# Relation products in four bands of 32 partitions, and silu through tanh, in a graph network on one core

**Profiler page.** One profiled execution on the slowest core, in us unless ns is written; L12 is line 12 of the kernel. 1 busy time (PEld: TensorE's weight loads), 2 busy tenths in 40 slices (PEclk: granted clock), 3 DMA queues, 4 the chain that ended last, 5 costly groups with the idle time before them and its releaser, 6 DMA issues. The chain is left out here.

```text
span 7858.7 us, 85701 instructions
## 1 busy us (share of the span) xinstructions
PE 4639.5 (59%) x24487; PEld 4110.7 (52%) x24487; DVE 5422.7 (69%) x14125; ACT 872.5 (11%) x2697; POOL 4933.2 (63%) x5168
## 2 busy tenths in 40 slices
PE   0444444666663566665566666866566587666665
PEld 0433443555552455555465555655555566555554
DVE  4333334677777899998799999447777654777776
ACT  0333331000000000000000000110000011000001
POOL 0777773777772777775677776047777502777770
PEclk8666666677776677777667776977777798777777
DMA  1444443666662444444344444356666535666661
GB/s 53 155 153 159 159 151 96 208 211 210 211 214 58 145 148 148 148 147 113 122 146 151 154 147 128 123 187 215 215 212 210 169 104 168 207 216 215 216 196 49
DMA packets 396868, 1264.54 MB, mean 161 GB/s; under 512 B 121861, under 2 KB 175679, under 8 KB 310015
## 3 DMA queue, kind: packets, MB, share of 16 engines
q1 hardware_dynamic: 195086, 766.00, 26.6%
q0 software_dynamic: 201328, 493.18, 22.0%
HBM read 1085.24 MB, written 173.47 MB: 160 GB/s over the span
## 5 line engine op out<-in xcount | busy, mean ns | idle before, releaser
L686 POOL DMA_INDIRECT gathered_rows<-table_l,gather_index x4176 | 4090.6, 980 | 1982.5 <-issue 1243.5
L1197 PE MATMUL ps<-weighted_rows,onehot 128*128 128x136 f32 (+2 forms) x8320 | 1748.4, 380 | 1500.7 <-DVE acc L1054 1498.7
L1197 PEld LDWEIGHTS ps<-weighted_rows,onehot 128*128 128x128 f32 x8320 | 1542.6, 274 | 1666.2 <-DVE acc L1054 908.0
L1164 PE MATMUL ps<-dst_side,onehot_t 128*128 x8320 | 1602.0, 355 | 140.2 <-issue 95.7
L1164 PEld LDWEIGHTS ps<-dst_side,onehot_t 128*128 128x128 f32 x8320 | 1467.1, 264 | 171.1 <-issue 99.0
L1054 DVE TENSOR_TENSOR acc<-acc,ps 128x136 f32 (+2 forms) x4160 | 1185.9, 285 | 107.8 <-PE ps L1197 7.2
L957 DVE TENSOR_TENSOR products<-gathered_rows,ps 128x512 f32<-128x512 f32 x836 | 564.8, 676 | 525.5 <-issue 240.2
L768 DVE TENSOR_TENSOR acc<-acc,ps 128x128 f32 x832 | 238.7, 287 | 695.7 <-PE ps L805 673.8
L977 DVE TENSOR_REDUCE scores<-products 128x16 f32<-128x512 f32 (+2 forms) x1040 | 709.2, 682 | 13.4
L686 POOL DMA_INDIRECT weights<-table_l,gather_index x612 | 579.5, 947 | 186.4 <-issue 173.3
L805 PE MATMUL ps<-gathered_rows,onehot 128*128 128x128 f32 x1664 | 340.5, 369 | 583.6 <-ACT gathered_rows L744 582.1
(11 more groups left out here) (286 smaller groups left out, 4660.1 us busy)
## 6 DMA issues: line engine op xcount, KB each, us to landing
onehot_t<-onehots_turned SPq DMA_DIRECT2D x260, 1024.0 KB
onehot<-onehots SPq DMA_DIRECT2D x260, 1024.0 KB, 5.1
gathered_rows<-table_l,gather_index POOLq DMA_INDIRECT x4176, 2.7
onehots<-onehot SPq DMA_DIRECT2D x52, 1024.0 KB, 6.9
onehots_turned<-onehot_t SPq DMA_DIRECT2D x52, 1024.0 KB, 4.3
table_l<-gathered_rows SPq DMA_DIRECT2D x50, 1024.0 KB, 4.4
segment_flags_sb<-segment_flags SPq DMA_DIRECT2D x1300, 8.2 KB
onehot<-type_mask_rows SPq DMA_DIRECT2D x50, 256.0 KB, 5.2
```

The source lines that it names most:

```text
L686: pool.indirect_dma_start(out=home(v, t // GC)[:, t % GC, :], out_offset=None, in_=table, in_offset=bass.IndirectOffsetOnAxis(ap=e.idx[:, ...
L1164: ins = nc.tensor.matmul(ps[:, BZ + k, g * P:(g + 1) * P], e.ohT[:, u, t * P:(t + 1) * P], kRows[:, bass.ds(bs[t % 8], D)], start=True, st ...
L1197: ins = nc.tensor.matmul(ps[:, BP + n % 4, 256 * g:256 * g + PW], e.oh[:, u, t, :], exvT[:, t, :], start=True, stop=True)
```

**Starting point.**

- time, median of 3: 7860.27 us (7859.96 to 7861.72)
- the profiled execution: 7860.48 us, span 7858.7 us
- TensorE, share of the span: 59%
- VectorE: 69%
- ScalarE: 11%
- GpSimd (edge gathers, by far the most): 63%
- mean granted clock of TensorE: 0.736
- relation products (L1897), first and last start: 4952.2 and 6604.4 us, 400 records
- finished layer, clamp (L2044), a full batch: 0.68 us, 14 in all
- the same, sum with 1 (L2047), a full batch: 0.42 us
- the same, reciprocal (L2048), a full batch: 3.35 us, 14 in all
- ScalarE table load, exp or sqrt: 1.28 us each

**Computes.**

```python
def typed_linear(x, types, W):            # y = x @ W[type]
    out = jnp.zeros((x.shape[0], W.shape[-1]), x.dtype)
    for t in range(W.shape[0]):
        out = out + jnp.where((types == t)[:, None], x @ W[t], 0.0)
    return out

def rel_apply(h, etype, W):               # per head, per relation: a 16 x 16 matrix
    out = jnp.zeros_like(h)
    for r in range(W.shape[1]):
        out = out + jnp.where((etype == r)[:, None, None], jnp.einsum('ehi,hio->eho', h, W[:, r]), 0.0)
    return out

def gt_layer(x, src, dst, ntype, etype, Wk, Wq, Wv, Wa, pri, Watt, Wmsg, skip, g, b):
    k, q, v = (typed_linear(x, ntype, W).reshape(n, H, HS) for W in (Wk, Wq, Wv))
    kw = rel_apply(k[src], etype, Watt)
    a = (kw * q[dst]).sum(-1) * pri[:, etype].T / SQRT_D
    alpha = ...                           # softmax of a over the edges of each dst
    m = rel_apply(v[src], etype, Wmsg)
    agg = jax.ops.segment_sum(alpha[..., None] * m, dst, num_segments=n)
    out = jax.nn.silu(typed_linear(agg.reshape(n, HID), ntype, Wa))
    al = jax.nn.sigmoid(skip[ntype])[:, None]
    out = out * al + x * (1.0 - al)
    return layernorm(out) * g + b
```

**Change tried.** Each head's 16 x 16 matrix touches only its own 16 rows, so two heads share a band of 32. The weights of a relation are held as four bands of 32 rows and 32 columns (packed: 512 columns of SBUF in place of 2,048). In place of four products of 128 rows and 512 columns for a block there are eight of 32 rows and 256 columns: for key and for value, one in each band. Each band writes a PSUM bank of its own, so two copies out of PSUM take two banks each, in runs of 32 values, and the table keeps its layout. The query product moves to another PSUM bank: bank 2 in the first stage, the key's and value's own bank 1 in the middle stage, where the copy of key and value now waits for the query. Silu is computed as 0.5 y (1 + tanh(y / 2)): ScalarE reads y from PSUM with Tanh, and VectorE's clamp, sum and reciprocal over the batch go away.

```diff
--- before.py
+++ after.py
@@ -1637,6 +1637,8 @@
 
 
 KW, WA, BD = 0, 3072, 4096
+BANDS = 4
+BAND = P // BANDS
 FIRSTS = [0, 2, 5, 9, 13, 17, 21, NB]
 NBATCH = len(FIRSTS) - 1
 PARTS = 4
@@ -1669,12 +1671,13 @@
 
 def relation_weights(nc, A, e, eng, S, layer):
 
-    bd = e.wts[:, BD:BD + 2048].rearrange("p (m r o) -> p m r o", m=2, r=RELS)
+    bd = e.wts[:, BD:BD + 2 * RELS * BAND].rearrange("p (m r o) -> p m r o", m=2, r=RELS)
     if layer == 0:
         eng.wait_ge(S["bd_zero"], 1)
     for m, name in enumerate(("Watt", "Wmsg")):
         for h in range(L3H):
-            eng.dma_start(bd[h * HS3:(h + 1) * HS3, m, :, h * HS3:(h + 1) * HS3],
+            at = h * HS3 % BAND
+            eng.dma_start(bd[h * HS3:(h + 1) * HS3, m, :, at:at + HS3],
                           A[f"L3_gnn_{name}"][layer, h].rearrange("r i o -> i r o")).then_inc(S["rw"], 16)
     eng.dma_start(e.small[:, 320:320 + RELS], A["L3_gnn_pri"][layer].unsqueeze(1).to_broadcast([L3H, HS3, RELS])).then_inc(S["rw"], 16)
 
@@ -1774,6 +1777,9 @@
     stage = [e.rflat[:, k * 2048:(k + 1) * 2048].rearrange("p (r c) -> p r c", r=RELS) for k in range(2)]
     aggs = [e.rflat[:, 4096 + k * 512:4608 + k * 512].rearrange("p (m d) -> p m d", d=D) for k in range(2)]
     tN, uN = (e.rflat[:, k:k + 512].rearrange("p (m d) -> p m d", d=D) for k in (5120, 5632))
+    kS, rows_of = BANDS // 2, [k.rearrange("p r (m i o) -> p i (r m) o", m=2, o=BAND) for k in stage]
+    qP = e.ps[:, 2, 0:D] if first else e.ps[:, 1, 2 * P:2 * P + D]
+    bands = e.ps[:, 4:8, :].rearrange("p i (q o) -> p i q o", o=BAND)
     kvS = [e.exv[:, k * 256:(k + 1) * 256] for k in range(2)]
     hTf = [e.exv[:, 512 + k * P:512 + (k + 1) * P] for k in range(2)]
 
@@ -1871,6 +1877,8 @@
             def key_and_value(b):
                 h = T.hTm[b % 2]
                 pe.wait_ge(S["t_masked"], b + 1)
+                if b >= 1:
+                    pe.wait_ge(S["q_taken"], b)
                 for n, col in ((0, KW), (1, KW + 2048)):
                     for t in range(TYPES):
                         ins = nc.tensor.matmul(e.ps[:, 1, n * P:(n + 1) * P], w[:, col + t * D:col + (t + 1) * D],
@@ -1879,24 +1887,26 @@
 
             def query(b):
                 h = T.hTm[b % 2]
-                if b >= 1:
-                    pe.wait_ge(S["staged"], b)
                 for t in range(TYPES):
-                    ins = nc.tensor.matmul(e.ps[:, 6, 0:D], h[:, t * P:(t + 1) * P],
+                    ins = nc.tensor.matmul(qP, h[:, t * P:(t + 1) * P],
                                            w[:, KW + 1024 + t * D:KW + 1024 + (t + 1) * D], start=(t == 0), stop=(t == TYPES - 1))
                 ins.then_inc(S["t_used"], 1)
 
             def relations(b):
+
                 pe.wait_ge(S["kv_copied"], b + 1)
                 if b >= 1:
                     pe.wait_ge(S["staged_k"], b)
+                    pe.wait_ge(S["staged"], b)
                 for m in range(2):
-                    if m == 1:
-                        pe.wait_ge(S["q_taken"], b + 1)
-                    for n in range(2):
-                        ins = nc.tensor.matmul(e.ps[:, 4 + 2 * m + n, :], kvS[b % 2][:, m * P:(m + 1) * P],
-                                               w[:, BD + m * 1024 + n * 512:BD + m * 1024 + (n + 1) * 512], start=True, stop=True)
-                    ins.then_inc(S["rel_done"], 1)
+                    for i in range(BANDS):
+                        lane = slice(i * BAND, (i + 1) * BAND)
+                        at = BD + m * RELS * BAND
+                        ins = nc.tensor.matmul(e.ps[:, 4 + i, :].rearrange("p (r m o) -> p m r o", m=2, o=BAND)[:, m],
+                                               kvS[b % 2][lane, m * P:(m + 1) * P],
+                                               w[lane, at:at + RELS * BAND].rearrange("p (r o) -> p r o", o=BAND), start=True, stop=True)
+                        if m == 1 and i % kS == kS - 1:
+                            ins.then_inc(S["rel_done"], 1)
 
             def last_turn(b, turned):
                 if b >= NB:
@@ -1947,9 +1957,11 @@
         @block.scalar
         def _(act):
             def exps(i):
-                n = len(blocks_in(i))
-                act.wait_ge(S["z"], i + 1)
-                nc.scalar.activation(uN[:, 0:n, :], uN[:, 0:n, :], ACT.Exp, scale=-1.0).then_inc(S["ez"], 1)
+                bs = blocks_in(i)
+                if i >= 1:
+                    act.wait_ge(S["h_made"], i)
+                act.wait_ge(S["a_used"], bs[-1] + 1)
+                nc.scalar.activation(uN[:, 0:len(bs), :], yb[i % 2][:, 0:len(bs), :], ACT.Tanh, scale=0.5).then_inc(S["th"], 1)
 
             def part(i, k):
                 if k == 0 and not first:
@@ -1973,19 +1985,18 @@
                     for k in parts(i, j, n):
                         part(i + 1, k)
                     continue
-                act.wait_ge(S["kv_done"], b + 1)
+                act.wait_ge(S["kv_done" if first else "t_used"], b + 1)
                 if b >= 2:
                     act.wait_ge(S["rel_done"], 2 * b - 2)
                 nc.scalar.activation(kvS[b % 2], e.ps[:, 1, 0:2 * P], ACT.Copy).then_inc(S["kv_copied"], 1)
                 act.wait_ge(S["t_used"], b + 1)
-                nc.scalar.activation(e.kN[:, b, :], e.ps[:, 6, 0:D], ACT.Copy).then_inc(S["q_taken"], 1)
+                nc.scalar.activation(e.kN[:, b, :], qP, ACT.Copy).then_inc(S["q_taken"], 1)
                 for k in parts(i, j, n):
                     part(i + 1, k)
                 act.wait_ge(S["rel_done"], 2 * b + 1)
                 if b >= 2:
                     act.wait_ge(S[f"written_{b % 2}"], 16 * (b // 2))
-                nc.scalar.activation(stage[b % 2][:, :, 0:D], e.ps[:, 4:6, :].rearrange("p a (r c) -> p (a r) c", c=D), ACT.Copy)\
-                    .then_inc(S["staged_k"], 1)
+                nc.scalar.activation(rows_of[b % 2][:, 0:kS], bands[:, 0:kS], ACT.Copy).then_inc(S["staged_k"], 1)
 
         @block.vector
         def _(dve):
@@ -2040,16 +2051,12 @@
                 if k == 0:
                     if i >= 1:
                         dve.wait_ge(S["h_made"], i)
-                    dve.wait_ge(S["a_used"], b0 + n)
-                    V.tensor_scalar(u, y, -80.0, None, ALU.max).then_inc(S["z"], 1)
                 elif k == 1:
-                    dve.wait_ge(S["ez"], i + 1)
-                    c.step(dve, V.tensor_scalar(u, u, 1.0, None, ALU.add))
-                    c.step(dve, V.reciprocal(u, u))
-                    ins = V.tensor_tensor(t, y, u, ALU.mult)
-                    ins.then_inc(S["y_free"], 1)
+
+                    dve.wait_ge(S["th"], i + 1)
+                    V.scalar_tensor_tensor(t, u, 1.0, y, ALU.add, ALU.mult).then_inc(S["y_free"], 1)
                     dve.wait_ge(S["y_free"], i + 1)
-                    c.step(dve, V.tensor_tensor(t, t, h, ALU.subtract))
+                    c.step(dve, V.scalar_tensor_tensor(t, t, 0.5, h, ALU.mult, ALU.subtract))
                     for m, b in enumerate(bs):
                         ins = V.scalar_tensor_tensor(t[:, m, :], t[:, m, :], al[:, b:b + 1], h[:, m, :], ALU.mult, ALU.add)
                     c.step(dve, ins)
@@ -2073,11 +2080,11 @@
             def scale_relations():
                 dve.wait_ge(S["rw"], REL_LOADS)
                 c.step(dve, V.tensor_scalar(e.small[:, 320:320 + RELS], e.small[:, 320:320 + RELS], HS3 ** -0.5, None, ALU.mult))
-                bd = w[:, BD:BD + 1024].rearrange("p (r o) -> p r o", r=RELS)
-                V.tensor_tensor(bd, bd, bc(e.small[:, 320:320 + RELS], D), ALU.mult).then_inc(S["bd_scaled"], 1)
+                bd = w[:, BD:BD + RELS * BAND].rearrange("p (r o) -> p r o", r=RELS)
+                V.tensor_tensor(bd, bd, bc(e.small[:, 320:320 + RELS], BAND), ALU.mult).then_inc(S["bd_scaled"], 1)
 
             if first:
-                V.memset(w[:, BD:BD + 2048], 0.0).then_inc(S["bd_zero"], 1)
+                V.memset(w[:, BD:BD + 2 * RELS * BAND], 0.0).then_inc(S["bd_zero"], 1)
                 merge_shares(nc, e, dve, c, S, 1)
                 dve.wait_ge(S["v"], 16)
                 for k in range(PARTS):
@@ -2126,7 +2133,7 @@
                 dve.wait_ge(S["rel_done"], 2 * b + 2)
                 if b >= 2:
                     dve.wait_ge(S[f"written_{b % 2}"], 16 * (b // 2))
-                V.tensor_copy(stage[b % 2][:, :, D:2 * D], e.ps[:, 6:8, :].rearrange("p a (r c) -> p (a r) c", c=D)).then_inc(S["staged"], 1)
+                V.tensor_copy(rows_of[b % 2][:, kS:BANDS], bands[:, kS:BANDS]).then_inc(S["staged"], 1)
                 if i == NBATCH - 2 and j == n - 1:
                     c.step(dve, V.memset(e.acc[:, :], 0.0))
```

**Estimate beforehand.** TensorE was taken to set the pace in the first two stages and VectorE's queue in the last. Savings of 40 + 55 + 26 = 121 us gave 7740 us, between 7712 and 7795; faster by over 0.2% had 0.95.

**Outcome.** The kernel now needs 1.7% less time.

The changed kernel takes 7724.63 us (median of 4, 7722.44 to 7727.08) against 7860.2 us, a ratio of 0.9827 with a 95% interval of 0.981 to 0.9844: 135.6 us less, where 7740 us was forecast.

What follows compares the result with a forecast made beforehand.

Steps and rivals of the forecast that it cites:

- the bound of the first stage: First stage: VectorE's masked copy then nearly touches the path, so blocks can't fall much under 7.2 us.
- the sum of 121 us: Whole kernel: 40 us from the first stage, 55 from the middle and 26 from the last.
- four bands at once: Relation products of the first two stages: a milder alternative with four bands running together, about 7725 us; no chance of its own.
- the low term for the last stage: Last stage: VectorE's queue is the path; removing reciprocal, clamp and sum saves some 26 us.
- two bands at a time: Relation products: a band's second pass waits for its first, so two run together; about 1.8 us a block, 1.6 less.
- First stage: 40 us forecast: First stage: 25 blocks each lose 1.6 us of relation products, 40 us.
- Middle stage: 55 forecast: Middle stage: 40 us from 1.6 us a block, 12 from long reciprocal blocks, some 3 ahead of the first block.
- Four slots, not six: Middle stage: in six batches the 12.81 us block with the long reciprocal also loses its extra 2.0 us, 12 us.
- 3 us ahead of the first block: Middle stage: some 3 us saved before its first block.
- its own three terms: Last stage, VectorE: reciprocal 3.35 us, clamp 0.68 and sum 0.42 go for each full batch; reciprocals total 21.1 us.
- 7880 us if the bands didn't overlap: Strongest opposite case: no overlap, extra weight loads and smaller products bring blocks over 3.44 + 1.2 us; slower had chance 0.02.

**Why the prediction was right, and which of its terms were too small.**

The prediction gave 7740 us with a range of 7712 to 7795; measured were 7724.63 us. The direction, the stages and the bound of the first stage held; the sum of 121 us was 15 short of 135.6. It named four bands at once, with about 7725 us, as a milder case beside its forecast, and that is what came. That this figure fits to a microsecond is partly chance, since it kept the low term for the last stage.

**The main cause.** The relation products of four bands of 32 rows run on TensorE at the same time, which takes the products of a block from 3.60 to 1.15 us in two stages where TensorE sets the pace. The bands alone, with the old silu, took 7781 us beside 7867 for the kernel before, 86 us of the 136 (94 us by the stages of the trace of its fastest execution). The tanh is the smaller part: with it alone the kernel took 7828 us, 40 us less, nearly all of it in the last stage (32.4 us) and the middle one (9.6 us). With all eight products reading one band, the same instructions and sizes took 3.65 us or more a block again, and the kernel 7929 us: it's the overlap that pays, not the smaller product. The Trainium skill, page "TensorE: Matmul & The Clock Gate", section "Why this matters for your kernels", says the same, that one product of 32 rows is no quicker than one of 128 and that four in different row groups ran 3.07 times as fast. The trace agrees: from the first relation pass to the next key product 3.44 us before and 1.07 us in the middle stage after (6349.84 to 6350.91), 3.2 times.

**The step that failed: two bands at a time.** Each f32 product runs as two passes, so the eight products of a block are sixteen. The prediction reckoned that a band's second f32 pass would hold up the next band, so about 1.8 us a block. The passes take 1.15 us, about what four at a time give (four rounds one after another, of 0.32, 0.22, 0.22 and 0.37 us). With the two loops exchanged, so that key and value of one band follow each other, they took 1.17 us and the kernel 7727 us. Program order isn't what limits the overlap. A model in which passes start in the order of the program and each also waits for its band is refuted by the 1.17 us: about 2.8 us were expected from it. The trace shows more: the last pass of the second band's value product, the twelfth by the program, is the fourteenth to start, and with the loops exchanged, where it is the eighth, it is the fourteenth again; on one band it was the twelfth. The page "TensorE: Matmul & The Clock Gate" of the Trainium skill, section "The mechanism", has products start and end strictly in order and only weight loads go ahead. The trace doesn't agree for f32 products in four bands, and the measurement decides, with one reserve: the order of the compiled instructions is known only from these starts.

**First stage: 40 us forecast, 47 measured.** The passes give up 2.3 us a block (3.44 to 1.15), but the block got only 1.75 shorter, 7.15 for 8.90 us. TensorE waits 0.34 us of it for VectorE's masked copy, and 0.2 us go to the neighbours: the key and value products take 3.84 us in place of 3.73, and the relation passes start 0.20 us behind the start of the transpose in place of 0.11. The prediction had this floor, at 7.2 us. Twenty slots that got 1.75 shorter make 35 us. Three long slots among the first five, in which TensorE waits for VectorE or runs at the lower clock, lost 10 us between them, and the end of the last block 2 us. A little of that is the packing itself: VectorE scales the packed key weights in 0.42 us in place of 1.23, once a stage, while TensorE waits.

**Middle stage: 55 forecast, 58 measured, by terms that were off both ways.** A slot is the time from one block's key product to the next block's. Fourteen slots in which TensorE also makes y, the typed product of the layer before, got 2.16 us shorter rather than 1.6 (30 us). The seven at the end have no such product and went from about 8.9 to 7.17 us (12 us), which the prediction didn't tell apart. Four slots, not six, had been 2.0 us longer for the reciprocal (8 us). Three long slots near the start lost 5 us between them, and the last block 1.5. The prediction's 3 us ahead of the first block had no row behind them and didn't come: from the first masked copy to the first key product it is 32.3 us before and 32.2 after. The tanh alone took 9.6 us off this stage.

**Last stage: 26 forecast, 32.5 measured, and the missing term is TensorE's clock.** The prediction counted VectorE's removed instructions, for which its own three terms make about 28 us over the seven batches rather than 26, and left TensorE at its pace. Before, TensorE waited 5.09 us for VectorE behind a reciprocal and then ran the 16 passes of a block in 3.62 us; the usual figure is 1.95. That is near the ratio of the two clocks, 1.2 and 2.4 GHz, and the granted clock was 0.50 from 7805 to 7809.5 us. The lines of before (TensorE's timeline in the last stage):

```profile
7804.81 0.45 PE L1908 MATMUL ps<-ident,h_nodes 128*128 128x128 f32 x1 [5.09 <-DVE onehot_t L1730]
...
7805.50 3.62 PE L1867 MATMUL ps<-weights,onehot_t 128*128 128x128 f32 x16
```

and of after, in a batch of four blocks, all of whose slots are 3.99 us:

```profile
7687.91 0.30 PE L1918 MATMUL ps<-ident,h_nodes 128*128 128x128 f32 x1 [1.51 <-DVE onehot_t L1733]
...
7688.33 1.95 PE L1873 MATMUL ps<-weights,onehot_t 128*128 128x128 f32 x16
```

The view by windows of a stretch around that pause before, and of a whole batch after (length, busy us of TensorE, its weight loads, VectorE, ScalarE and GpSimd; granted clock; DMA share; GB/s):

```profile
7789.00:7813.00 24.00, 13.98 (x90) 12.96 (x90) 19.09 (x43) 4.79 (x9) 0.00 (x0) 0.81 0.22 64
```

```profile
7676.00:7692.00 16.00, 9.97 (x81) 9.12 (x82) 12.85 (x32) 4.48 (x8) 0.00 (x0) 1.00 0.25 83
```

The granted clock is 0.81 before and 1.00 after. The two full batches from 7776 us on took 21.6 and 23.1 us, and take 16.0 now, 5.6 and 7.1 us less, though only 4.45 us of VectorE's work (3.35 + 0.68 + 0.42) went away. The run that shows it: with 21.1 us of reciprocals put back in this stage alone, it grew by 30.1 us, and the 16 passes behind the pauses that four of them brought took 3.25 to 3.62 us. The Trainium skill, page "TensorE: Matmul & The Clock Gate", section "Why this matters for your kernels", tells authors to leave TensorE no long pauses between bursts; the trace agrees, with the slow passes behind a pause of 4.66 or 5.09 us and the fast ones behind 1.51 us.

**What the prediction had on the other side.** It feared 7880 us if the bands didn't overlap. On one band the kernel took even more, 7929 us, because the granted clock fell to 0.82 in the first stage and 0.84 in the middle one. It was not the doubled weight loads that cost it: with all on one band the passes of a block took 3.65 us where the clock was full, near the 3.44 of before. The risk was real and larger than priced; what kept it away is the overlap.

**What to carry to other kernels.**

Block-diagonal weights are worth packing into bands of 32 partitions where TensorE sets the pace: here each band had its own PSUM bank (no run put two into one). Then look for what stands behind TensorE, here a masked copy for which it waits 0.34 of the 2.3 us. Where VectorE's queue is the path and TensorE waits in it, price a removed VectorE instruction at more than its own time if the pause behind it was long enough to bring TensorE's lower clock: here 30.1 us for 21.1. Reciprocals over whole tiles (3.35 us for 512 columns, against 0.69 for a two-input instruction of the same size) are the first to replace by another formula.

**What the hardware showed that was not expected.**

- Sixteen passes of 32 rows, one after another on a single band for 3.65 us or more a block, brought the lower clock although TensorE hardly paused: 0.82 in the stage, with TensorE busy in 247 of 250 us, against 0.99 with 128-row products and 0.98 with four bands overlapping. The clock fell from 2.4 to 1.2 GHz, for instance, at 5048.2, 5058.5, 5078.9 and 5089.2 us, each time in narrow passes or within 0.4 us of their end; those from 5066.04 to 5069.69 us brought no fall. Why was not tested.
- The overlap doesn't depend on the order of the products in the program: 1.15 us with all keys ahead of all values, 1.17 us with key and value of one band side by side. By their starts, passes of one band stay 0.22 us apart, and those of different bands start within 0.02 to 0.04 us of each other, some of them ahead of their place in the program.
- Between the relation passes and the next block's first weight load there is a gap of 0.33 us in the middle stage that no other engine causes, as the timeline of the weight loads shows (0.24 us at this place before):

```profile
6349.84 0.74 PEld L1905 LDWEIGHTS ps<-weights,weighted_rows 32*128 32x128 f32 x16 [0.17 <-issue]
...
6350.91 3.65 PEld L1884 LDWEIGHTS ps<-onehot,weights 128*128 128x128 f32 x32 [0.33 <-issue]
```

The Trainium skill, page "TensorEngine Tiling (Array Packing)", section "Key Properties", says that changing the tiling mode drains the engine; the gaps of 0.17 us going in (none before) and 0.33 us coming out may be that, and with them the 0.2 us a block that the neighbouring products lost, but no run isolated them.
